# Banded attention: band applied to the exponentials by GpSimd, output bias added to the residual by GpSimd

## Chip, cores and metric

One core of one Trainium2 chip runs the whole program. The metric is the time of one execution in microseconds (us). The engines are named as in the profile: PE (matrix products; PEld is its weight load), DVE (vector), ACT (scalar, activations), POOL (GpSimd) and SP, which here only issues DMAs.

## What is computed

Four decoder layers over x of 8 batches x 256 tokens x 128 features. Each layer is `x = x + tanh(g) * attention(layernorm(x), ctx)` and then `x = x + tanh(g') * ffn(layernorm(x))`. The change touches the attention of layers 0, 2 and 3. All have 16 heads of 8 features; layers 0 and 3 are banded, layer 2 is not:

```python
scores = einsum('bhqd,bhkd->bhqk', q, k) / sqrt(8)
scores = where(abs(i - j) <= 64, scores, -inf)    # layers 0 and 3 only
ctx = einsum('bhqk,bhkd->bhqd', softmax(scores), v)
y = ctx @ Wo.T + bo
```

## The kernel before

`attention` works through U = 16 units; a unit is 8 heads of one batch. With a band, a tile of 128 queries (or keys) meets only W = 192 keys (or queries), so a head's scores are two blocks of 128x192. Every engine has its own instruction stream, written by hand as one loop over steps t and slots h = 0..7, and waits on counting semaphores. In step t and slot h PE makes two things:

- **S** (`scores`): scores of unit t, head h, queries on partitions. DVE takes the row maxima of it (`maxima`, L573), from which a shift is built and sent by DMA into a row of the stacked queries.
- **T** (`scores_t`): the transposed scores of unit t-2, head h, with the shift already in them. ACT takes the exponentials of it into the buffer `pt` (`exps`, L462).

S and T have two PSUM banks each, so PE may run two heads ahead of DVE and of ACT. In a banded layer each S and each T begins with `put_mask`: a product of the identity and a bf16 mask (0 or -1e30) over all 384 columns of the bank, to which the two score products then add.

For each group of four heads one **pv** product (`pv`, L356) multiplies the exponentials by the values. It stands two heads behind: the pv of heads 0 to 3 follows T of head 5, that of heads 4 to 7 follows T of head 1 of the next step. ACT copies its result, PE transposes it (`turn_ctx`), and DVE normalises it.

Two steps make one batch. The **even** step also carries, for a later batch, `project_qk` right after the pv of slot 5, ACT's `split_q_high` (L444) and `split_k_high`, DVE's `split_low`; and, for an earlier batch, PE's `out` in slot 6 (product with Wo, then a product of a row of ones and `bo`, L387), DVE's `finish` (L605: residual plus gate times output, then statistics), POOL's two instructions for the reciprocal deviation (L513, L515), and PE's wait for the new residual before `turn_ctx` in slot 7. `split_q_high` also waits for the DMAs that stack the parts of the batch before, which SP issues once the T products that used the same ring slot are done. POOL has nothing else to do after its memsets at the start of a layer.

Of the kernel before, what the change touches and what calls it, by code (L numbers as in the profile page):

```python
# [18 lines left out]
ALU = mybir.AluOpType  # L19
# [3 lines left out]
P = 128  # L23
# [19 lines left out]
class Chip:  # L43
# [16 lines left out]
    def sb(self, name, shape, dt=F32):  # L60
        return self.ctx.enter_context(self.nc.sbuf_tensor(name, shape, dt))
# [124 lines left out]
def attention(c, L, w, gate, window=0, rope=False, next_loads=()):  # L186
# [23 lines left out]
    (ct_in0, ct_in1, proj_q, proj_v, split_q, va_ready, stacked0, stacked1, n_ready, max_ready, shT_ready, sh_ready,  # L210
     shifted, t_ready, p_ready, pv_ready, o_ready, trT_ready, rc_ready, cn_ready, cnT_ready, cnT_copied,
     po_ready, resid, st_ready, mv_ready, rstd_ready, xn_ready, xT_ready, xnT_ready, zeroed, kf_ready, k_turned,
     v_turned) = (
        sem(n) for n in (
            "ctx_loaded0", "ctx_loaded1", "qk_projected", "v_projected", "qk_split", "v_ready", "stacked0",
            "stacked1", "scores_ready", "max_ready", "maxT_ready", "shift_ready", "shift_stacked",
            "scoresT_ready", "probs_ready", "pv_ready", "ctx_copied", "ctx_turned", "recip_ready", "ctx_normed",
            "ctxT_ready", "ctxT_copied", "out_ready", "resid_ready", "ln_stats", "ln_mv", "ln_rstd", "ln_xn",
            "ln_xT", "ln_xnT", "zeroed", "k_roped", "k_turned", "v_turned"))
    ct_in, stacked = [ct_in0, ct_in1], [stacked0, stacked1]  # L220
    with ExitStack() as own:
        sb = lambda n, s, d=F32: own.enter_context(nc.sbuf_tensor(pre + n, s, d))
# [7 lines left out]
        va = sb("va", [P, 3, TPB, H, 32])  # L230
        mx = sb("mx", [P, 2, HU, TPB])
        sh = sb("sh", [HU, 2, 2, S], F32R)
        pt = sb("pt", [P, PROBS, TPB, S])
        os_ = sb("os", [P, 2, S])
        rc = sb("rc", [P, 2, TPB, 4])
        cn = sb("cn", [P, TPB, D])
# [7 lines left out]
        with nc.Block() as block:  # L244
# [47 lines left out]
            def _(pe):  # L292
# [41 lines left out]
                def scores_t(u, h):  # L334
                    n, r = u * HU + h, u % RING
                    need(pe, p_ready, n - 1)
                    if h == 0:
                        pe.wait_ge(shifted, 32 * (u + 1))
                    if window:
                        put_mask(TPS[n % 2])  # L340
                    for t in range(TPB):
                        m = pe.matmul(TPS[n % 2][:, t * W:(t + 1) * W], KS[:, r, h, t * P:(t + 1) * P],  # L342
                                      QS[:, r, h, lo[t]:lo[t] + W], start=not window, stop=True,
                                      skip_group_check=bool(window))
                    m.then_inc(t_ready, 1)

                def pv(u, g):
                    G = 2 * u + g
                    pe.wait_ge(p_ready, 4 * (G + 1))
                    need(pe, o_ready, G)  # L350
                    pe.wait_ge(va_ready, u // 2 + 1)
                    for t in range(TPB):
                        for j in range(4):
                            n = 4 * G + j
                            h = n % H
                            m = pe.matmul(OPB[32 * j:32 * j + 32, lo[t]:lo[t] + W], va[:, u // 2 % 3, t, h, :],  # L356
                                          pt[:, n % PROBS, t, 0:W], start=(t == 0), stop=(t == 1),
                                          skip_group_check=bool(window))
                    m.then_inc(pv_ready, 1)

# [21 lines left out]
                def out(b):  # L382
                    pe.wait_ge(cnT_copied, b + 1)
                    for t in range(TPB):
                        pe.matmul(MISC[:, t * D:(t + 1) * D], cnT[:, t * P:(t + 1) * P], w["WoT"],
                                  start=True, stop=False)
                        m = pe.matmul(MISC[:, t * D:(t + 1) * D], c.ones[0:1, :], w["bo"], start=False, stop=True)  # L387
                    m.then_inc(po_ready, 1)

                def turn_ln(b):  # L390
# [46 lines left out]
            @block.scalar  # L437
            def _(act):
                def split_q_high(b):
                    act.wait_ge(proj_q, b + 1)  # L440
                    if b >= 1:
                        act.wait_ge(stacked[0], stack_loads(2 * b - 2))
                        act.wait_ge(stacked[1], stack_loads(2 * b - 1))
                    act.activation(parts[:, 0, :], PA[:, 0:S], ACT.Identity, bias=w["bq"]).then_inc(split_q, 1)  # L444

                def split_k_high(b):
                    if rope:
                        act.wait_ge(kf_ready, b + 1)
                        act.copy(parts[:, 2, :], kf[:, 2, :]).then_inc(split_q, 1)
                    else:  # L450
                        act.activation(parts[:, 2, :], PA[:, S:2 * S], ACT.Identity, bias=w["bk"]).then_inc(split_q, 1)

                def exps(u, h):
                    n = u * HU + h
                    act.wait_ge(t_ready, n + 1)
                    need(act, pv_ready, (n - PROBS) // 4 + 1)
                    src = TPS[n % 2][:, 0:TPB * W]
                    if window:
                        src = src.rearrange("p (t n) -> p t n", t=TPB)
                    else:  # L460
                        src = src.rearrange("p (t n) -> p t n", t=TPB)
                    act.activation(pt[:, n % PROBS, :, 0:W], src, ACT.Exp, scale=scale).then_inc(p_ready, 1)  # L462

                def copy_ctx(u, g):
                    G = 2 * u + g
                    act.wait_ge(pv_ready, G + 1)
                    need(act, trT_ready, G - 1)
                    act.copy(os_[:, G % 2, :], OPB[:, 0:S]).then_inc(o_ready, 1)

                def copy_normed(b):  # L470
                    act.wait_ge(cnT_ready, b + 1)
                    need(act, po_ready, b)
                    act.copy(cnT[:], MISC[:, 0:S]).then_inc(cnT_copied, 1)

                def copy_ln(b):
                    act.wait_ge(xT_ready, b + 1)
                    act.copy(c.xnT[:, TPB * b:TPB * (b + 1), :].rearrange("p t n -> p (t n)"),
                             MISC[:, 0:S]).then_inc(xnT_ready, 1)

                for s, all_loads in w["loaded"]:  # L480
                    act.wait_ge(s, all_loads)
                split_q_high(0)
                split_k_high(0)
                for t in range(U + 6):
                    T, T3 = 0 <= t - 2 < U, 0 <= t - 3 < U
                    b4, b5 = (t - 4) // 2, (t - 5) // 2
                    for h in range(HU):
                        if T:
                            exps(t - 2, h)
                        if h == 1 and T3:  # L490
                            copy_ctx(t - 3, 1)
                        if h == 2 and t % 2 == 1 and 0 <= b5 < B:
                            copy_ln(b5)
                        if h == 4 and t % 2 == 0 and 0 <= b4 < B:
                            copy_normed(b4)
                        if h == 5 and t % 2 == 0 and t // 2 + 1 < B:
                            split_q_high(t // 2 + 1)
                        if h == 6 and t % 2 == 0 and t // 2 + 1 < B:
                            split_k_high(t // 2 + 1)
                        if h == 5 and T:  # L500
                            copy_ctx(t - 2, 0)

            @block.gpsimd
            def _(g):
                c.clear_spent(g)

                g.memset(QS[:, 0].bitcast(F32), 0.0).then_inc(q_cleared, 1)
                g.memset(va[:], 1.0).then_inc(zeroed, 1)
                for r in range(1, RING):
                    g.memset(QS[:, r].bitcast(F32), 0.0).then_inc(q_cleared, 1)  # L510
                for b in range(B):
                    g.wait_ge(mv_ready, 2 * (b + 1))
                    g.tensor_scalar(ve[:], mv[:, :, 1], LN_EPS, None, ALU.add).then_inc(rstd_ready, 1)  # L513
                    g.wait_ge(rstd_ready, 2 * b + 1)
                    g.tensor_tensor(rstd[:], ve[:], c.mhalf[:, 0:TPB], ALU.pow).then_inc(rstd_ready, 1)  # L515

            @block.vector
            def _(v):
# [82 lines left out]

                def finish(b):
                    v.wait_ge(po_ready, b + 1)
                    xs = c.x[:, TPB * b:TPB * (b + 1), :].rearrange("p t n -> p (t n)")
                    v.scalar_tensor_tensor(xs, MISC[:, 0:S], gate, xs, ALU.mult, ALU.add).then_inc(resid, 1)  # L605
                    v.wait_ge(resid, b + 1)
# [1032 lines left out]
def program(nc, a, out):  # L1639
    with ExitStack() as ctx:  # L1640
# [31 lines left out]
        att0.load("bq", [P, 1], col(a["L0_bq"]))  # L1672
        att0.load("bk", [P, 1], col(a["L0_bk"]))
        att0.load("bv", [P, D], wide("L0_bv"))
        att0.load("bo", [1, D], row(a["L0_bo"]))
        att0["mask"] = mask

        experts0 = Weights("experts0")
# [21 lines left out]

        att2 = Weights("att2")
        att2.load_all("L2_", square("WqT", "WkT", "WkTs", "WoT", "WvT", "WvTs"))
        att2.load("bo", [1, D], row(a["L2_bo"]))
        att2.load("cosT", [P, S], a["rope_cosT"])
        att2.load("sinT", [P, S], a["rope_sinT"])
        att2.load("cs", [P, 2, TPB, D], a["rope_cs"])
# [12 lines left out]

        att3 = Weights("att3")  # L1720
        att3.load_all("L3_", square("WqT", "WvT", "WoT"))
        att3.load("bo", [1, D], row(a["L3_bo"]))
        att3.update(WkT=att3["WqT"], bq=0.0, bk=0.0, bv=None, mask=mask)

        gate_att = lambda layer: c.gates_t[:, layer:layer + 1]
# [96 lines left out]
```

## Time and profile before

| | before |
|---|---|
| runs (three) | 1730.53, 1728.05, 1729.63 us; median 1729.63 us |
| profiled execution, first to last instruction | 1728.5 us, granted clock 0.925 |
| PE busy | 1517.0 us (88%) |
| DVE, ACT, POOL busy | 953.8, 796.1, 278.5 us |
| attention of layers 0 and 3, about | 30 to 230 us and 1310 to 1510 us of the span |

The profiled execution's span is what the trace shows of its own time; the median of the runs, which holds what lies around the span too, is 1.1 us above it. Busy shares are means over stages with different limits; what matters here is what PE, ACT and POOL wait for inside the attention stages.

### The profile page before, as it was taken

What the parts mean: (1) busy time and instruction counts of PE and PEld (TensorE: products, weight loads), DVE (VectorE), ACT (ScalarE), POOL (GpSimd) and SP (SyncE); (2) the same over time, 40 slices, a digit from 0 to 9 for tenths busy, and PEclk for the clock granted to TensorE, in tenths of its full rate; (3) what the DMA queues carried; (4) which work ended last, traced back from release to release, by engine and by line L of the source; (5) the groups of instructions that cost most, each with busy time, mean ns of one, the idle gap of its engine ahead of it and who ended that gap; (6) DMA issues with size and microseconds to landing.
All of it is one profiled execution on the core that took longest, in us unless ns stands there. A gap on an engine that the chain in (4) does not pass through costs nothing. (4 is left out here: it accounts for less than half of the span.)

```text
span 1728.5 us, 30960 instructions
## 1 busy us (share of the span) xinstructions
PE 1517.0 (88%) x11180; PEld 1274.0 (74%) x11180; DVE 953.8 (55%) x2770; ACT 796.1 (46%) x1922; POOL 278.5 (16%) x328
## 2 busy tenths in 40 slices
PE   1899978995999999995568998899994999899999
PEld 1788755894788888873346666799994888689998
DVE  4666644455778887867767875422125667441111
ACT  1344533202777777755325555344440445543333
POOL 4000010011444444434400001000002000010000
PEclk9899979896999999996769998799997999889999
DMA  6332100002000000000052220000002222000000
GB/s 197 55 47 44 22 1 1 1 1 107 4 5 5 5 4 2 1 2 1 8 142 48 45 39 2 1 1 1 1 1 42 48 50 44 4 1 7 7 7 7
DMA packets 35782, 43.61 MB, mean 25 GB/s; under 512 B 6748, under 2 KB 32944, under 8 KB 34992
## 3 DMA queue, kind: packets, MB, share of 16 engines
q1 hardware_dynamic: 35632, 41.63, 11.7%
q8 instruction: 92, 1.51, 0.4%
q14 instruction: 58, 0.48, 0.1%
HBM read 20.31 MB, written 1.05 MB: 12 GB/s over the span
## 5 line engine op out<-in xcount | busy, mean ns | idle before, releaser
L1018 DVE SCALAR_TENSOR_TENSOR x_res<-bank,F_gates,x_res 128x128 f32<-128x128 f32 x384 | 108.1, 344 | 352.1 <-PE bank L769 351.9
L573 DVE TENSOR_REDUCE L_mx<-bank 128x2 f32<-128x384 f32 (+1 forms) x384 | 222.6, 595 | 114.0 <-PE bank L329 110.4
L462 ACT ACTIVATE L_pt<-bank 128x384 f32<-128x384 f32 (+1 forms) x384 | 199.2, 527 | 174.0 <-PE bank L342 171.9
L329 PE MATMUL bank<-L_k_stack,L_q_stack 128*128 128x192 f32 (+1 forms) x768 | 200.1, 347 | 20.0 <-DMA L_k_stack<-L_parts 13.6
L769 PEld LDWEIGHTS bank<-place_early,F_ht 128*128 128x128 f32 x1792 | 206.7, 192 | 3.1
L843 ACT ACTIVATE F_ht<-bank,experts_b 128x512 f32<-128x512 f32 x176 | 117.6, 688 | 197.6 <-PE bank L740 197.5
L769 PE MATMUL bank<-place_early,F_ht 128*128 128x128 f32 x1792 | 206.9, 275 | 0.0
L318 PE MATMUL bank<-window_mask,identb 128*128 128x384 bf16 x512 | 176.1, 344 | 30.2 <-DMA L_k_stack<-L_parts 23.4
L342 PE MATMUL bank<-L_q_stack,L_k_stack 128*128 128x192 f32 (+1 forms) x768 | 181.4, 320 | 0.4 <-ACT L_pt L462 0.2
L329 PEld LDWEIGHTS bank<-L_k_stack,L_q_stack 128*128 128x128 f32 x768 | 141.4, 206 | 40.1 <-DVE L_mx L573 19.4
L1538 POOL TENSOR_SCALAR L_pn<-L_pn,L_rs 128x256 f32<-128x256 f32 x128 | 138.6, 1083 | 192.2 <-DVE L_rs L1560 189.4
L738 PE MATMUL bank<-F_xh,F_wh 128*128 128x512 f32 x304 | 133.3, 439 | 4.6 <-ACT F_ht L843 4.6
L342 PEld LDWEIGHTS bank<-L_q_stack,L_k_stack 128*128 128x128 f32 x768 | 134.7, 197 | 3.4 <-ACT L_pt L462 2.1
L843 ACT ACTIVATE F_ht<-bank 128x512 f32<-128x512 f32 x128 | 76.2, 598 | 120.3 <-PE bank L740 114.7
L1494 ACT ACTIVATE L_pn<-bank,L_nm 128x256 f32<-128x256 f32 x256 | 119.4, 474 | 23.4 <-DVE L_nm L1583 23.4
L739 PE MATMUL bank<-F_xl,F_wh 128*128 128x512 f32 x304 | 124.1, 408 | 0.0
L740 PE MATMUL bank<-F_xh,F_wl 128*128 128x512 f32 x304 | 123.9, 408 | 0.0
L769 PEld LDWEIGHTS bank<-place_middle,F_ht 128*128 128x128 f32 x1024 | 119.5, 192 | 2.5
L769 PE MATMUL bank<-place_middle,F_ht 128*128 128x128 f32 x1024 | 119.7, 275 | 0.0
L1583 DVE TENSOR_REDUCE L_nm<-bank 128x2 f32<-128x512 f32 x128 | 87.6, 685 | 19.9 <-PE bank L1370 18.8
L513 POOL TENSOR_SCALAR L_ve<-L_mv 128x2 f32<-128x2 f32 x24 | 5.3, 222 | 553.2 <-DVE L_mv L611 553.2
L318 PEld LDWEIGHTS bank<-window_mask,identb 128*128 128x128 bf16 x512 | 50.0, 98 | 58.5 <-DMA L_k_stack<-L_parts 19.8
(272 smaller groups left out, 2852.0 us busy)
## 6 DMA issues: line engine op xcount, KB each, us to landing
L_q_stack<-L_parts SPq DMA_DIRECT2D x144, 64.0 KB
L_k_stack<-L_parts SPq DMA_DIRECT2D x144, 64.0 KB
L_ct<-in_ctxT SPq DMA_DIRECT2D x32, 128.0 KB, 2.9
place_early<-in_F_W SPq DMA_DIRECT2D x2, 2048.0 KB, 10.4
place_middle<-in_F_W SPq DMA_DIRECT2D x2, 2048.0 KB
place_early<-in_F_W SPq DMA_DIRECT2D x1, 1536.0 KB
L_q_stack<-L_sh SPq DMA_DIRECT2D x96, 8.0 KB
x_res<-in_x SPq DMA_DIRECT2D x4, 256.0 KB, 3.8
```

Of the source, the lines that this page charges most:

```text
L318: pe.matmul(bank[:, 0:TPB * W], c.identb[:], w["mask"][:].rearrange("p t n -> p (t n)"), start=True, stop=False, skip_group_check=True)
L329: m = pe.matmul(NPS[n % 2][:, t * W:(t + 1) * W], QS[:, r, h, t * P:(t + 1) * P], KS[:, r, h, lo[t]:lo[t] + W], start=not window, stop=Tru ...
L342: m = pe.matmul(TPS[n % 2][:, t * W:(t + 1) * W], KS[:, r, h, t * P:(t + 1) * P], QS[:, r, h, lo[t]:lo[t] + W], start=not window, stop=Tru ...
L462: act.activation(pt[:, n % PROBS, :, 0:W], src, ACT.Exp, scale=scale).then_inc(p_ready, 1)
L573: v.tensor_reduce(mx[:, u % 2, h, :], NPS[n % 2][:, 0:TPB * W].rearrange("p (t n) -> p t n", t=TPB), AX.X, ALU.max).then_inc(max_ready, 1)
L738: pe.matmul(UB[n % 4][:, :], wh[:, cols], xh[:, q, :], start=True, stop=False)
L739: pe.matmul(UB[n % 4][:, :], wh[:, cols], xl[:, q, :], start=False, stop=False)
L740: pe.matmul(UB[n % 4][:, :], wl[:, cols], xh[:, q, :], start=False, stop=True).then_inc(up_ready, 1)
L769: m = pe.matmul(YB[n % 2][:, t * D:(t + 1) * D], ht[:, k % HR, f, t * P:(t + 1) * P], w["W2"][:, (x * FT + f) * D:(x * FT + f + 1) * D], s ...
L843: act.activation(ht[:, k % HR, f, :], UB[n % 4][:, :], act_f, bias=b).then_inc(h_ready, 1)
L1494: act.activation(pn[:, n % 4, t, :], NPS[n % 2][:, t * S:(t + 1) * S], ACT.Exp, bias=nm[:, n % 4, t:t + 1], accum_out=sm[:, n % 4, t:t + 1 ...
L1538: g.tensor_scalar(pn[:, n % 4, 0, :], pn[:, n % 4, 0, :], rs[:, n % 4, 0:1], None, ALU.mult).then_inc(norm0_ready, 1)
```

## The change

Four things change in `attention`.

1. T products carry no mask any more; S products keep theirs. After ACT's exponentials of a head, POOL runs two `affine_select` over the outer 127 columns of both blocks: `band_far` zeroes those past the band on one side, `band_near` on the other. POOL's order is far(n), near(n-1), far(n+1), near(n), and pv waits for the near selects of its four heads.
2. `out` has no product for the bias. POOL multiplies the bias, now loaded over 128 partitions, by the gate, and adds it to the residual of all 8 batches before its loop; `finish` waits for that. This holds for layers 0, 2 and 3.
3. `pt` holds 8 heads of 384 columns instead of 6 of 512 in banded layers.
4. POOL's two instructions for a batch's deviation move into its loop, after slot 6's selects of the even step.

```diff
+    probs_done = banded if window else p_ready
+    PR = 8 if window else PROBS
-        pt = sb("pt", [P, PROBS, TPB, S])
+        pt = sb("pt", [P, PR, TPB, W])
...
-                    if window:
-                        put_mask(TPS[n % 2])
                     for t in range(TPB):
...
-                                      QS[:, r, h, lo[t]:lo[t] + W], start=not window, stop=True,
-                                      skip_group_check=bool(window))
+                                      QS[:, r, h, lo[t]:lo[t] + W], start=True, stop=True)
...
-                    pe.wait_ge(p_ready, 4 * (G + 1))
+                    pe.wait_ge(probs_done, 4 * (G + 1))
...
-                        m = pe.matmul(MISC[:, t * D:(t + 1) * D], c.ones[0:1, :], w["bo"], start=False, stop=True)
...
+                g.tensor_scalar(w["bo"], w["bo"], gate, None, ALU.mult).then_inc(gated_bias, 1)
+                g.wait_ge(gated_bias, 1)
                 for b in range(B):
+                    xs = c.x[:, TPB * b:TPB * (b + 1), :]
+                    g.tensor_tensor(xs, xs, w["bo"].rearrange("p (a d) -> p a d", a=1).broadcast_to([P, TPB, D]),
+                                    ALU.add).then_inc(biased, 1)
+
+                def band_far(n):
+                    g.wait_ge(p_ready, n + 1)
+                    far = pt[:, n % PR, :, WINDOW + 1:W]
+                    g.affine_select(out=far, in_=far, compare_op=ALU.is_ge, fill=0.0, base=-1,
+                                    pattern=[[WINDOW, TPB], [-1, P - 1]], channel_multiplier=1).then_inc(far_cut, 1)
+
+                def band_near(n):
+                    g.wait_ge(far_cut, n + 1)
+                    near = pt[:, n % PR, :, 0:P - 1]
+                    g.affine_select(out=near, in_=near, compare_op=ALU.is_ge, fill=0.0, base=WINDOW,
+                                    pattern=[[-WINDOW, TPB], [1, P - 1]], channel_multiplier=-1).then_inc(banded, 1)
...
+                for t in range(U + 6):
+                    b4 = (t - 4) // 2
+                    for h in range(HU):
+                        n = (t - 2) * HU + h
+                        if window and 0 <= n < U * HU:
+                            band_far(n)
+                        if window and 0 <= n - 1 < U * HU:
+                            band_near(n - 1)
+                        if h == 6 and t % 2 == 0 and 0 <= b4 < B:
+                            rstds(b4)
...
                     v.wait_ge(po_ready, b + 1)
+                    v.wait_ge(biased, b + 1)
...
-        att0.load("bo", [1, D], row(a["L0_bo"]))
+        att0.load("bo", [P, D], wide("L0_bo"))
```

On PE, at slot 5 of a step of layer 0, the last S and T before a pv stood so (`L_pt` holds the exponentials, `L_va` the values):

```order
L318 MATMUL bank<-window_mask,identb 128x384 [waits L0_max_ready]
L329 MATMUL bank<-L_k_stack,L_q_stack 128x192 x2
L318 MATMUL bank<-window_mask,identb 128x384 [waits L0_probs_ready]
L342 MATMUL bank<-L_q_stack,L_k_stack 128x192 x2
L356 MATMUL bank<-L_pt,L_va 32x192 [waits L0_v_ready,L0_ctx_copied,L0_probs_ready]
L356 MATMUL bank<-L_pt,L_va 32x192 x7
```

With the change the same place reads:

```order
L320 MATMUL bank<-window_mask,identb 128x384 [waits L0_max_ready]
L331 MATMUL bank<-L_k_stack,L_q_stack 128x192 x2
L342 MATMUL bank<-L_q_stack,L_k_stack 128x192 [waits L0_probs_ready]
L342 MATMUL bank<-L_q_stack,L_k_stack 128x192
L355 MATMUL bank<-L_pt,L_va 32x192 [waits L0_v_ready,L0_ctx_copied,L0_probs_banded]
L355 MATMUL bank<-L_pt,L_va 32x192 x7
```

T has lost its mask row, and the pv, at the same place, waits for POOL's semaphore instead of ACT's.

On POOL, after the memsets of layer 0, two batches' deviations stood directly behind each other:

```order
L510 MEMSET L_q_stack 128x2048 x3
L513 TENSOR_SCALAR L_ve<-L_mv 128x2 [waits L0_ln_mv]
L515 TENSOR_TENSOR L_rstd<-L_ve,mhalf 128x2 [waits L0_ln_rstd]
L513 TENSOR_SCALAR L_ve<-L_mv 128x2 [waits L0_ln_mv]
L515 TENSOR_TENSOR L_rstd<-L_ve,mhalf 128x2 [waits L0_ln_rstd]
```

With the change the first deviation stands here, in an even step:

```order
L517 AFFINE_SELECT L_pt<-L_pt 128x2x127 [waits L0_probs_ready]
L523 AFFINE_SELECT L_pt<-L_pt 128x2x127 [waits L0_probs_far_cut]
L528 TENSOR_SCALAR L_ve<-L_mv 128x2 [waits L0_ln_mv]
L530 TENSOR_TENSOR L_rstd<-L_ve,mhalf 128x2 [waits L0_ln_rstd]
L517 AFFINE_SELECT L_pt<-L_pt 128x2x127 [waits L0_probs_ready]
L523 AFFINE_SELECT L_pt<-L_pt 128x2x127 [waits L0_probs_far_cut]
```

The rows above the deviation are far of head 6 and near of head 5, those below it far of head 7 and near of head 6: the selects of later heads stand behind the deviation, which waits for DVE.

## Rows read from the trace of the kernel before

**Rows 1.** The page's part 1: busy time, share and instructions of each engine.

```profile
PE 1517.0 (88%) x11180; PEld 1274.0 (74%) x11180; DVE 953.8 (55%) x2770; ACT 796.1 (46%) x1922; POOL 278.5 (16%) x328
```

**Rows 2.** Windows of one batch, layer 0: length, busy of each engine, granted clock, DMA.

```profile
113.00:134.00 21.00, 20.72 (x194) 17.20 (x192) 14.39 (x44) 10.49 (x24) 0.89 (x2) 1.00 0.31 48
```

**Rows 3.** Timeline, layer 0, PE and ACT: start, us, engine, line, operation.

```profile
100.69 0.34 PE L318 MATMUL bank<-window_mask,identb 128*128 128x384 bf16 x1
...
101.07 0.34 PE L318 MATMUL bank<-window_mask,identb 128*128 128x384 bf16 x1
...
101.27 0.49 ACT L462 ACTIVATE L_pt<-bank 128x384 f32<-128x384 f32 x1 [0.53 <-PE bank L342]
```

**Rows 4.** Timeline, layer 2 (no mask), PE.

```profile
935.54 0.40 PE L342 MATMUL bank<-L_q_stack,L_k_stack 128*128 128x256 f32 x2
935.78 0.38 PE L373 MATMUL bank<-ident,L_os 128*128 128x128 f32 x2
```

**Rows 5.** Timeline, layer 0, PE at a probability-value product.

```profile
102.14 0.86 PE L356 MATMUL bank<-L_pt,L_va 128*32 128x192 f32 x16
...
102.93 0.34 PE L318 MATMUL bank<-window_mask,identb 128*128 128x384 bf16 x1
```

**Rows 6.** Timeline, layer 0, an even step: SP, PE, ACT, POOL.

```profile
91.81 0.23 POOL L513 TENSOR_SCALAR L_ve<-L_mv 128x2 f32<-128x2 f32 x1 [53.89 <-DVE L_mv L611]
...
100.29 0.65 SPq L263 DMA_DIRECT2D L_q_stack<-L_parts  x1
...
107.34 0.70 PE L300 MATMUL bank<-xnT,att_WqT 128*128 128x256 f32 x2
...
108.31 0.33 PE L318 MATMUL bank<-window_mask,identb 128*128 128x384 bf16 x1
...
109.19 0.47 ACT L444 ACTIVATE L_parts<-bank,att_bq 128x256 fp32r<-128x256 f32 x1 [2.04 <-DMA L_q_stack<-zrow]
...
109.39 0.48 PE L387 MATMUL bank<-att_bo,ones 1*128 1x128 f32 x2
...
109.81 0.50 ACT L462 ACTIVATE L_pt<-bank 128x384 f32<-128x384 f32 x1
...
112.12 0.44 PE L373 MATMUL bank<-ident,L_os 128*128 128x128 f32 x2
...
112.95 0.22 POOL L513 TENSOR_SCALAR L_ve<-L_mv 128x2 f32<-128x2 f32 x1 [20.11 <-DVE L_mv L611]
...
113.26 0.71 POOL L515 TENSOR_TENSOR L_rstd<-L_ve,mhalf 128x2 f32<-128x2 f32 x1
```

**Rows 7.** POOL by line: ns min/median/max of L130, L1634; then busy us, mean ns.

```profile
L130 POOL TENSOR_SCALAR_AFFINE_SELECT ident<-ones x1: 292/292/292, 1.3 to 1.3; 128x128 f32<-128x128 f32 x1
...
L1634 POOL TENSOR_SCALAR_AFFINE_SELECT window_mask<-window_mask x4: 345/369/394, 8.3 to 9.9; 128x192 bf16<-128x192 bf16 x4
...
L1538 POOL TENSOR_SCALAR L_pn<-L_pn,L_rs 128x256 f32<-128x256 f32 x128 | 138.6, 1083 | 192.2 <-DVE L_rs L1560 189.4
```

**Rows 8.** Timeline, layer 0: first and last probability-value product.

```profile
65.92 0.86 PE L356 MATMUL bank<-L_pt,L_va 128*32 128x192 f32 x16
...
218.78 0.86 PE L356 MATMUL bank<-L_pt,L_va 128*32 128x192 f32 x16 [0.36 <-ACT L_pt L462]
```

**Rows 9.** Timeline, layer 2: the residual and what PE waits for.

```profile
947.67 0.48 DVE L605 SCALAR_TENSOR_TENSOR x_res<-bank,gates_t,x_res 128x256 f32<-128x256 f32 x1
...
948.20 0.44 PE L373 MATMUL bank<-ident,L_os 128*128 128x128 f32 x2 [0.47 <-DVE x_res L605]
```

**Rows 10.** Windows of 4 us, layer 2.

```profile
1014.00:1018.00 4.00, 2.52 (x16) 1.56 (x20) 3.86 (x17) 1.19 (x2) 0.93 (x2) 0.83 0.30 61
1018.00:1022.00 4.00, 4.00 (x27) 2.89 (x20) 2.93 (x6) 1.23 (x3) 0.00 (x0) 0.50 0.42 49
```

**Rows 11.** Timeline, SP's queue at the start: two weight loads.

```profile
6.44 0.43 SPq L122 DMA_DIRECT2D att_bv<-in_L_bv  x1
6.92 0.34 SPq L122 DMA_DIRECT2D att_bo<-in_L_bo  x1
```

More of the change, by code:

```diff
@@ L212, in attention @@
      po_ready, resid, st_ready, mv_ready, rstd_ready, xn_ready, xT_ready, xnT_ready, zeroed, kf_ready, k_turned,
-     v_turned) = (
+     v_turned, far_cut, banded, gated_bias, biased) = (
         sem(n) for n in (
@@ L218, in attention @@
             "ctxT_ready", "ctxT_copied", "out_ready", "resid_ready", "ln_stats", "ln_mv", "ln_rstd", "ln_xn",
-            "ln_xT", "ln_xnT", "zeroed", "k_roped", "k_turned", "v_turned"))
+            "ln_xT", "ln_xnT", "zeroed", "k_roped", "k_turned", "v_turned", "probs_far_cut", "probs_banded", "gated_bias", "biased"))
+    probs_done = banded if window else p_ready
+    PR = 8 if window else PROBS
     ct_in, stacked = [ct_in0, ct_in1], [stacked0, stacked1]
@@ L356, in pv @@
                             m = pe.matmul(OPB[32 * j:32 * j + 32, lo[t]:lo[t] + W], va[:, u // 2 % 3, t, h, :],
-                                          pt[:, n % PROBS, t, 0:W], start=(t == 0), stop=(t == 1),
+                                          pt[:, n % PR, t, :], start=(t == 0), stop=(t == 1),
                                           skip_group_check=bool(window))
@@ L384, in out @@
                     for t in range(TPB):
-                        pe.matmul(MISC[:, t * D:(t + 1) * D], cnT[:, t * P:(t + 1) * P], w["WoT"],
-                                  start=True, stop=False)
-                        m = pe.matmul(MISC[:, t * D:(t + 1) * D], c.ones[0:1, :], w["bo"], start=False, stop=True)
+                        m = pe.matmul(MISC[:, t * D:(t + 1) * D], cnT[:, t * P:(t + 1) * P], w["WoT"],
+                                      start=True, stop=True)
                     m.then_inc(po_ready, 1)
@@ L455, in exps @@
                     act.wait_ge(t_ready, n + 1)
[L456 to L462, printed above, removed]
+                    need(act, pv_ready, (n - PR) // 4 + 1)
+                    src = TPS[n % 2][:, 0:TPB * W].rearrange("p (t n) -> p t n", t=TPB)
+                    act.activation(pt[:, n % PR, :, :], src, ACT.Exp, scale=scale).then_inc(p_ready, 1)
                 def copy_ctx(u, g):
@@ L510, in _, with rstds @@
                     g.memset(QS[:, r].bitcast(F32), 0.0).then_inc(q_cleared, 1)
+                for s, all_loads in w["loaded"]:
+                    g.wait_ge(s, all_loads)
+                g.tensor_scalar(w["bo"], w["bo"], gate, None, ALU.mult).then_inc(gated_bias, 1)
+                g.wait_ge(gated_bias, 1)
                 for b in range(B):
+                    xs = c.x[:, TPB * b:TPB * (b + 1), :]
[11 more added lines that the diff above has]
+                                    pattern=[[-WINDOW, TPB], [1, P - 1]], channel_multiplier=-1).then_inc(banded, 1)
+                def rstds(b):
                     g.wait_ge(mv_ready, 2 * (b + 1))
@@ L1702, in program @@
         att2.load_all("L2_", square("WqT", "WkT", "WkTs", "WoT", "WvT", "WvTs"))
-        att2.load("bo", [1, D], row(a["L2_bo"]))
+        att2.load("bo", [P, D], wide("L2_bo"))
         att2.load("cosT", [P, S], a["rope_cosT"])
@@ L1721, in program @@
         att3.load_all("L3_", square("WqT", "WvT", "WoT"))
-        att3.load("bo", [1, D], row(a["L3_bo"]))
+        att3.load("bo", [P, D], wide("L3_bo"))
         att3.update(WkT=att3["WqT"], bq=0.0, bk=0.0, bv=None, mask=mask)
```

## Prediction

> **What bounds the kernel now.** The page shows PE busy for 88% of the span and POOL for 16% [rows 1], a mean over very different stages, so I go to the banded stages alone. The windows of one batch there show PE busy 20.72 of 21.00 us at the full granted clock, DVE 14.39, ACT 10.49 and POOL 0.89 [rows 2]. PE is the bound by that view, with little to spare on the chain beside it: POOL's instruction for a batch comes every 112.95 - 91.81 = 21.14 us [rows 6], and the timeline of an even step shows what sets this. SP starts stacking at 100.29, ACT waits for the last of these DMAs until 109.19, its next exponentials start at 109.81, and PE's transpose at 112.12 waits for the residual that comes out of the same chain [rows 6]. So two things run side by side: PE's own work, and in even steps a chain DMA, ACT, DVE, PE. Work taken from PE pays in full in odd steps only.
>
> **What the masks are worth.** A T with mask takes from 100.69 to 101.07, 0.38 us [rows 3]; a T of layer 2, which has none, 0.24, though its products have 256 columns and not 192 [rows 4]. A mask is worth 0.14 us, and 128 of them go in each banded layer: 18 us of PE work. The S beside it keeps its mask, 0.38.
>
> **What the wait costs.** The pv now waits for near(n) of its last head, and POOL runs far(n+1) before near(n). far(n+1) needs the exponentials of head n+1, whose T stands only one S and one T (0.62 us) ahead of pv. From the issue end of a T to the start of its exponentials are 101.27 - 101.07 = 0.20 us, and the exponentials take 0.49 [rows 3]; a hand-over through a semaphore is 0.09 (L513 ends at 113.17, L515 starts at 113.26) [rows 6]. So with selects of A us each, near(n) is done 0.20 + 0.49 + 0.09 + 2A + 0.09 = 0.87 + 2A after that T: PE stands still at every one of the 32 pvs of a layer, even with an idle POOL.
>
> It gets longer because POOL then starves. After a pv is released, the next T follows the pv (102.93 - 102.14 = 0.79 us [rows 5]) and an S. POOL has by then finished what it had; it starts again with the exponentials of that T and has six selects to do before the next release. An interval from one release to the next is therefore 0.79 + 0.38 + 0.24 + 0.20 + 0.49 + 0.09 + 6A + 0.09 = 2.28 + 6A.
>
> **A.** No row shows this select. The nearest are the same operation over 128 columns of f32, 292 ns, and over 192 of bf16, 345 to 394, mean 369 [rows 7]. From 292 and the mean: 77 / 64 = 1.20 ns a column, so 254 columns take 292 + 126 x 1.20 = 443 ns. I take A = 0.44. The lowest of the four gives 0.83 ns and A = 0.40, the highest 1.59 and 0.49; if each block costs what an instruction costs, 2 x 292 = 0.58; the far end is a select as slow as POOL's scaling of 256 columns, 1.08 [rows 7].
>
> The Trainium skill's "GPSIMD Engine Reference" (section 4.1, Engine selection) calls one-input work on this engine roughly line-rate; at its 1.2 GHz that is an estimate of 0.83 ns a column, the lowest row's slope, and the sum below would be 1756 us. The Trainium skill's same page (section 7, Performance pitfalls) gives 2.03 cycles an element for loops that compare and select, unless unrolled; that is an estimate of 1.69 ns a column, A near 0.51, and about 1795 us. The mean row lies between.
>
> **The sum.** With A = 0.44 an ordinary interval is 2.28 + 2.64 = 4.92 us. The one of an even step from the pv of slot 5 on is longer. After pv (0.79) come the projections (108.31 - 107.34 = 0.97), so ACT can split at 0.79 + 0.97 + 0.20 = 1.96. The DMAs for that split take 109.19 - 100.29 = 8.90 us from the end of the step before; by the same intervals the split comes 9.8 us after it, so they are hidden. From the split to the exponentials of head 6 are 0.62, and from there to the end of L515 113.97 - 109.81 = 4.16 [rows 6]. Only then come far 7, near 6, far 0, near 7: 0.62 + 4.16 + 1.96 + 4 x 0.44 + 0.09 = 8.59. PE, which waits only for the residual (112.12 - 109.81 = 2.31 after head 6's exponentials begin) and then has two S and T (1.24) and two transposes (about 0.6), would be there at 2.58 + 4.15 = 6.7, 1.9 us earlier: what is late next is POOL, with four selects queued behind a deviation that waits for DVE. A batch takes 3 x 4.92 + 8.59 = 23.35 us against 21.14.
>
> Over a layer there are 31 intervals from the first pv to the last: 20 ordinary ones (98.4); step 2's, without deviation, 2.58 + 0.49 + 0.09 + 2.64 + 0.09 = 5.9; five of 8.59 (43.0); step 14's, without projections, about 6.6; and in steps 16 and 17, where S is gone, 4.5, 6.2, 4.5 and 4.1. That is 173.2 us, against 218.78 - 65.92 = 152.9 [rows 8]: 20 longer. The first pv I leave where it is: five masks earlier, two selects later. 171 selects lie on this path, so 0.01 us of A is 1.7 us a layer.
>
> The bias product of `out` is a pair of 0.48 us twice a batch [rows 6]. In a full even step nothing on the chain waits for it: the residual waits behind ACT's and DVE's splits, and PE waits for the residual, in layer 2 too (DVE's L605 at 947.67, PE's wait ends at 948.20 [rows 9]). It counts in step 14 and 16 (done above) and in the last batch of each layer, about 1 us each, and in layer 2 about 2.5 in all. POOL's eight adds of the bias, at most as dear as its 1.08 us scaling, lie in the 53.89 us that POOL idles before its first deviation [rows 6]; uncovered they would cost 9 us a layer. The larger `pt` frees buffers that nothing waits for. Three bias loads grow to the shape of L0_bv, whose issue takes 0.43 against 0.34 [rows 11]: 0.3 us on SP's queue at the start.
>
> Then the clock. In layer 2 a stretch with PE busy 2.52 of 4 us was followed by one at 0.50 [rows 10], the lower of its two levels. The even step's long interval leaves PE idle for about a third. I take one fall for every third of the 14 long intervals, each costing the doubled pv, S and T (1.4 us): 6 us.
>
> Sum: 2 x (20.4 - 1) - 2.5 + 0.3 + 6 = +42.6, on the profiled span of 1728.5, plus the 1.1 us by which the median of the runs stands above it: **1772 us**.
>
> **Rivals.**
> - The clock falls in all 14 long intervals: 14 us more, 1786. For it: rows 10; against it: the other stretches of layer 2 like that one kept their clock.
> - The selects are much slower, a fixed cost for each block or slower still: 342 x 0.14 = 48 us more, 1820, and 1990 at 1.08. The two-dimensional pattern speaks for it; the two select rows, both cheap, against it.
> - No change: with A near 0.33 the 36 us without clock are gone. Both select rows put A at 0.40 or more.
> - Faster, about 1700: POOL keeps up, so that PE finds the exponentials banded. Then odd steps lose eight masks, 8 x 0.14 = 1.1 us a batch, even ones stay on the DMA chain, and with the last steps and the bias a layer gains some 14 us. The point from which this holds is 0.87 + 2A under the 0.62 to 0.95 us that PE needs from that T to its pv: A of 0.04. No row comes near; it needs the program order not to bind as I read it.
>
> **How the numbers follow.** About 0.2% is what a measurement of this kernel tells from no change. My forecast, A between 0.40 and 0.49 with no falls to twice those of the sum, 1752 to 1795: 0.57. Clock falls everywhere: 0.13. Slow selects: 0.13. No change: 0.08. Faster: 0.09. So slower 0.83, same 0.08, faster 0.09. The range 1732 to 1820 leaves out faster, part of no change and the dearer half of slow selects, some 2 in 10; the forecast's own is 1752 to 1795.
>
> **What would show it.** Select rows of 0.40 to 0.49; L528 every 23 to 24 us in layer 0; pv's wait put down to POOL at nearly every group, 1 to 2 us each; PE busy near 17 of 23 us in a batch; layer 2 within 3 us of before. I would be wrong if pv did not wait, if selects were under 0.33 or over 0.55, or if PE ran for long at the lower clock.

## The result and the profile after

| | before | after |
|---|---|---|
| median of 4 runs each, same chip | 1728.84 us | 1748.97 us (1746.45 to 1752.91) |
| ratio, 95% interval | | 1.0126 [1.0099, 1.0153] |
| profiled execution, granted clock | 1728.5 us, 0.925 | 1744.7 us, 0.922 |

The kernel before has here, beside the three runs shown above, a fourth of 1721.92 us. The change costs 20 us by the medians and 22 us by the ratio. The forecast was slower, 1772; the measured time is inside the range of 1732 to 1820 and 3 us under the narrower one, 1752 to 1795, that the forecast calls its own. About half of the forecast loss came.

The page's part 1 of the changed kernel, beside [rows 1]: PE has 54 us less to do, POOL 210 more.

```profile
PE 1462.7 (84%) x10828; PEld 1222.2 (70%) x10828; DVE 951.5 (55%) x2770; ACT 796.7 (46%) x1922; POOL 488.2 (28%) x867
```

One batch of layer 0 by windows, beside [rows 2] (length, busy PE, PEld, DVE, ACT, POOL, clock): a batch is 22 us, and PE has work for 17.8 of them.

```profile
113.00:135.00 22.00, 17.81 (x174) 14.38 (x174) 14.47 (x43) 10.15 (x24) 12.72 (x34) 1.00 0.26 45
```

PE's waits (waiting instruction, what for, us in all, times, longest) say where the rest went: 62 of the 64 pvs wait for the near select.

```profile
PE bank L355 <- POOL L_pt L523: 54.0, 62, 2.5
```

The selects by line (x count, busy us, mean ns, idle before), and the timeline of an ordinary interval, the one that ends with the pv at 105.23:

```profile
L517 POOL TENSOR_SCALAR_AFFINE_SELECT L_pt<-L_pt 128x254 f32<-128x254 f32 x256 | 105.0, 410 | 148.1 <-ACT L_pt L456 147.7
L523 POOL TENSOR_SCALAR_AFFINE_SELECT L_pt<-L_pt 128x254 f32<-128x254 f32 x256 | 104.9, 410 | 0.0
```

```profile
100.81 0.86 PE L355 MATMUL bank<-L_pt,L_va 128*32 128x192 f32 x16 [0.82 <-POOL L_pt L523]
...
101.97 0.39 PE L342 MATMUL bank<-L_q_stack,L_k_stack 128*128 128x192 f32 x2
102.20 0.34 PE L320 MATMUL bank<-window_mask,identb 128*128 128x384 bf16 x1
...
102.96 0.41 POOL L517 TENSOR_SCALAR_AFFINE_SELECT L_pt<-L_pt 128x254 f32<-128x254 f32 x1 [1.48 <-ACT L_pt L456]
...
103.32 0.41 POOL L523 TENSOR_SCALAR_AFFINE_SELECT L_pt<-L_pt 128x254 f32<-128x254 f32 x1
...
103.68 0.41 POOL L517 TENSOR_SCALAR_AFFINE_SELECT L_pt<-L_pt 128x254 f32<-128x254 f32 x1
...
104.04 0.41 POOL L523 TENSOR_SCALAR_AFFINE_SELECT L_pt<-L_pt 128x254 f32<-128x254 f32 x1
...
104.40 0.41 POOL L517 TENSOR_SCALAR_AFFINE_SELECT L_pt<-L_pt 128x254 f32<-128x254 f32 x1
...
104.77 0.41 POOL L523 TENSOR_SCALAR_AFFINE_SELECT L_pt<-L_pt 128x254 f32<-128x254 f32 x1
...
105.23 0.86 PE L355 MATMUL bank<-L_pt,L_va 128*32 128x192 f32 x16 [0.64 <-POOL L_pt L523]
```

Six selects between the first exponentials after a pv and the next pv, as forecast, and POOL idle for 1.48 us ahead of them. But each select begins 0.36 us after the one ahead of it, though it lasts 0.41: what counts on the path is 0.36, and the prediction had 0.44. The interval, 100.81 to 105.23, is 4.42 us; 2.28 + 6 x 0.36 gives 4.44.

The long interval of an even step, ending at 117.96:

```profile
109.65 0.86 PE L355 MATMUL bank<-L_pt,L_va 128*32 128x192 f32 x16 [0.38 <-POOL L_pt L523]
...
114.59 0.44 PE L372 MATMUL bank<-ident,L_os 128*128 128x128 f32 x2 [0.92 <-DVE x_res L632]
...
115.42 0.22 POOL L528 TENSOR_SCALAR L_ve<-L_mv 128x2 f32<-128x2 f32 x1 [1.80 <-DVE L_mv L638]
...
115.73 0.71 POOL L530 TENSOR_TENSOR L_rstd<-L_ve,mhalf 128x2 f32<-128x2 f32 x1
...
116.41 0.41 POOL L517 TENSOR_SCALAR_AFFINE_SELECT L_pt<-L_pt 128x254 f32<-128x254 f32 x1
...
117.96 0.86 PE L355 MATMUL bank<-L_pt,L_va 128*32 128x192 f32 x16 [1.14 <-POOL L_pt L523]
```

It runs from 109.65 to 117.96, 8.31 us, where 6.83 + 4 x 0.36 gives 8.27, and has the parts foretold: POOL idle until DVE's statistics, the deviation, four selects, then the pv.

### The profile page after: what moved, and what is told of

It is laid out like the page before. It is cut to its first block and busy times, and to the rows that moved or that the text cites. A ratio compares the mean times of both kernels' runs of the same rounds, so it can differ in the third digit from the quotient of the medians.

```text
span 1744.7 us, 30827 instructions
## 1 busy us (share of the span) xinstructions
PE 1462.7 (84%) x10828; PEld 1222.2 (70%) x10828; DVE 951.5 (55%) x2770; ACT 796.7 (46%) x1922; POOL 488.2 (28%) x867
## 5 line engine op out<-in xcount | busy, mean ns | idle before, releaser
L342 PE MATMUL bank<-L_q_stack,L_k_stack 128*128 128x192 f32 (+1 forms) x768 | 156.6, 289 | 1.0 <-DMA L_q_stack<-L_sh 0.4
L517 POOL TENSOR_SCALAR_AFFINE_SELECT L_pt<-L_pt 128x254 f32<-128x254 f32 x256 | 105.0, 410 | 148.1 <-ACT L_pt L456 147.7
L355 PE MATMUL bank<-L_pt,L_va 128*32 128x192 f32 (+1 forms) x1536 | 92.6, 360 | 54.8 <-POOL L_pt L523 54.0
L342 PEld LDWEIGHTS bank<-L_q_stack,L_k_stack 128*128 128x128 f32 x768 | 121.0, 199 | 8.2 <-issue 3.7
L320 PE MATMUL bank<-window_mask,identb 128*128 128x384 bf16 x256 | 89.7, 350 | 32.4 <-DMA L_k_stack<-L_parts 23.5
## 6 DMA issues: line engine op xcount, KB each, us to landing
place_early<-in_F_W SPq DMA_DIRECT2D x2, 2048.0 KB, 10.4
```

## Experiments

Ratios are to the kernel before on the same chip; each experiment had 4 to 12 runs, the kernel before 25 beside the first four experiments below and 11 beside the other three, on another chip. Theory: the pv waits because of the **order** of POOL's instructions (near(n) behind far(n+1), selects behind a deviation). Rival: POOL has too much **work**.

**Near directly behind far.**

```diff
-                        if window and 0 <= n - 1 < U * HU:
-                            band_near(n - 1)
+                            band_near(n)
```

> The changed kernel, but POOL runs near(n) directly behind far(n); as many selects, each near now waits for the select right before it. Order theory (pv waits because near(n) stands behind far(n+1), whose exponentials come late, and because POOL starves and then has six selects to do): the ordinary interval from pv to pv falls from 4.43 to about 4.05 us, the long one of the even step from 8.3 to about 7.8 until the stacking DMAs bind it, a batch from 22.2 to about 20.9; about 20 us less than the changed kernel, 1729. Work theory (POOL's selects cost what they cost, whatever their order): no gain, 1749 or a little more for the semaphore waits between the two selects.

Measured: 0.9986 [0.9972, 1.0001], 1723.8 us against 1726.5. With as many selects in another order the loss against the kernel before is gone. The band part is still not free: the bias part alone is at 0.9937 (below), so about 8 us of band loss remain. Ordinary pvs of layer 0 come every 3.93 to 3.98 us, where 4.05 was expected, and most of their rows show no wait. The long interval did not fall to 7.8 as expected: it is 8.66 us, 0.35 more than in the changed kernel, and is left with the residual and 0.53 us of POOL:

```profile
108.76 0.86 PE L355 MATMUL bank<-L_pt,L_va 128*32 128x192 f32 x16
...
114.66 0.44 PE L372 MATMUL bank<-ident,L_os 128*128 128x128 f32 x2 [1.88 <-DVE x_res L631]
...
117.42 0.86 PE L355 MATMUL bank<-L_pt,L_va 128*32 128x192 f32 x16 [0.53 <-POOL L_pt L523]
```

**Deviation one slot later.**

```diff
-                        if h == 6 and t % 2 == 0 and 0 <= b4 < B:
+                        if h == 7 and t % 2 == 0 and 0 <= b4 < B:
```

> The changed kernel, but POOL's two instructions for the deviation stand behind the selects of slot 7 instead of slot 6, so far 7 and near 6 go ahead of them. Order theory: the long interval shortens by two selects, 0.72 us, in 14 even steps, of which the stacking DMAs take back some; 5 to 10 us less than the changed kernel, about 1741. Work theory: no gain, 1749.

Measured: 1.0095 [1.0078, 1.0111], 1742.4 us. The ordinary interval stays at 4.43, the long one falls from 8.31 to 7.56, 0.75 where 0.72 was expected. So the place of the deviation is one part of the loss, 5 to 7 us of it:

```profile
110.63 0.86 PE L355 MATMUL bank<-L_pt,L_va 128*32 128x192 f32 x16 [0.39 <-POOL L_pt L523]
...
118.19 0.86 PE L355 MATMUL bank<-L_pt,L_va 128*32 128x192 f32 x16 [0.42 <-POOL L_pt L523]
```

**Both.**

> Both moves: near(n) directly behind far(n), and the deviation behind slot 7's selects. Order theory: the last near of the even step is then done before the deviation starts, the long interval is what PE and the DMA chain need (about 7.6), a batch about 19.9 us against 21.1 of the kernel before; about 1715, faster than both kernels. Work theory: 1749.

Measured: 0.996 [0.9944, 0.9975], 1719.6 us, faster than both kernels as expected. The parts came out otherwise than expected: batches of layer 0 up to the fifth deviation take 20.58 us in the mean and not 19.9, and the first long interval is 7.05, but the later ones are 7.87 to 8.88 and not 7.6. Waits of pv for POOL are 10.4 us in all:

```profile
PE bank L372 <- DVE x_res L631: 22.2, 18, 2.2
...
PE bank L355 <- POOL L_pt L523: 10.4, 20, 1.8
```

PE's wait for the residual was 15.2 us in the changed kernel:

```profile
PE bank L372 <- DVE x_res L632: 15.2, 18, 1.4
```

The chain DMA, ACT, DVE, PE of even steps is late next, as the rival "faster" had it.

**Narrow selects** over the outermost 32 columns of each side; the rest of the band is left unmasked under T.

```diff
-                    far = pt[:, n % PR, :, WINDOW + 1:W]
+                    far = pt[:, n % PR, :, W - 32:W]
...
-                    near = pt[:, n % PR, :, 0:P - 1]
+                    near = pt[:, n % PR, :, 0:32]
```

> The changed kernel in its own order, with selects over the outermost 32 columns of each block only, so 64 instead of 254 columns (it leaves out the rest of the band). A select should take about 0.23 us, 0.18 from start to start. Order theory: ordinary intervals are then bound by the hand-over from the T before, about 4.1 us, the long one about 7.6 plus the stacking DMAs; a batch near 20.5 to 21, about 1728, so that a quarter of the select work still leaves most of the loss against a kernel without waits. Work theory: 342 selects on the path at 0.18 us less each, 62 us less, 1690.

Measured: 1.0014 [1.0002, 1.0026], 1729.0 us. A select of 64 columns begins 0.19 or 0.20 us after the one ahead of it and lasts 0.24:

```profile
107.43 0.24 POOL L517 TENSOR_SCALAR_AFFINE_SELECT L_pt<-L_pt 128x64 f32<-128x64 f32 x1 [0.17 <-ACT L_pt L456]
107.63 0.24 POOL L523 TENSOR_SCALAR_AFFINE_SELECT L_pt<-L_pt 128x64 f32<-128x64 f32 x1
```

With selects of half the time the changed kernel gains 19 to 20 us, a third of the 58 that work would give (342 x 0.17), and less than the 24 that the new order gives with full selects. Ordinary intervals of layer 0 are 4.04 or 4.05 us, close to the 4.1 expected, and the time is that of the order theory, 1728. This run alone is a weak test: the kernel with near directly behind far shows that an ordinary interval needs 3.93 to 3.98 us when no pv waits, so the 58 could not come in full. It is the change of order, with as many selects of the same size, that speaks against the amount of work as the cause.

**Far twice**, the second behind near of the head before.

```diff
-                            band_far(n)
+                            band_far(n, False)
                         if window and 0 <= n - 1 < U * HU:
                             band_near(n - 1)
+                        if window and 0 <= n < U * HU:
+                            band_far(n, True)
...
```

> The changed kernel with every far select done a second time, behind near of the head before; the output is unchanged. This adds 256 selects, 92 us of POOL work at 0.36. Theory (selects stand in line between a T and the next pv): two more in an ordinary interval (4.44 to 5.16 us), one more in the long one, so about 18 us a layer, 36 in all: 1785, a ratio near 1.033. Rival (POOL idles 148 us ahead of the far selects, and the second ones fall into that idle time, only the hand-overs count): the changed kernel's 1749, a ratio near 1.013.

Measured: 1.0347 [1.0328, 1.0365], 1787.8 us; the theory gave 1.033. The ordinary interval is 5.15 or 5.16 us, as worked out (here L525 is near; it waits for the second far of its head):

```profile
104.44 0.86 PE L355 MATMUL bank<-L_pt,L_va 128*32 128x192 f32 x16 [1.13 <-POOL L_pt L525]
...
109.59 0.86 PE L355 MATMUL bank<-L_pt,L_va 128*32 128x192 f32 x16 [1.37 <-POOL L_pt L525]
...
114.75 0.86 PE L355 MATMUL bank<-L_pt,L_va 128*32 128x192 f32 x16 [1.11 <-POOL L_pt L525]
...
123.38 0.86 PE L355 MATMUL bank<-L_pt,L_va 128*32 128x192 f32 x16 [1.52 <-POOL L_pt L525]
```

The long one is 8.63 (114.75 to 123.38), where 8.27 + 0.36 gives 8.63. Of the four selects that an interval gained, the two that stand between its first T and its pv cost their 0.36 us in full; the other two fall into POOL's wait, whose idle time ahead of the far selects goes from 148.1 to 96.6 us.

**Bias part alone** on the kernel before.

```diff
-                                  start=True, stop=False)
-                        m = pe.matmul(MISC[:, t * D:(t + 1) * D], c.ones[0:1, :], w["bo"], start=False, stop=True)
+                                  start=True, stop=True)
...
+                    g.tensor_tensor(xs, xs, w["bo"].rearrange("p (a d) -> p a d", a=1).broadcast_to([P, TPB, D]),
+                                    ALU.add).then_inc(biased, 1)
```

> The kernel before with only the bias part of the change: the masks stay, no select runs. Theory (the prediction's term, -1 in each banded layer, -2.5 in layer 2, +0.3 for the loads): 4 us under before, a ratio near 0.998. Rival (nothing on the path waits for the bias product, or the eight adds come late): 1.000 or above, with waits of L613 put down to POOL's adds in the second case.

Measured: 0.9937 [0.9924, 0.995], 1715.3 us against 1727.5: 11 to 12 us, three times the 4 expected. From the first deviation to the last a layer is shorter by 4.96, 4.87 and 4.45 us (layers 0, 2, 3). In layer 0, 4.2 of it lie in the last three batches (1.01, 1.02, 2.17), where no split stands ahead of the residual. In the last one, before, four products alternate, nearly all at the lower clock (granted 0.50 from 222 us on):

```profile
222.24 0.80 PE L385 MATMUL bank<-att_WoT,L_cnT 128*128 128x128 f32 x2 [0.46 <-ACT L_cnT L473]
...
222.97 0.79 PE L387 MATMUL bank<-att_bo,ones 1*128 1x128 f32 x2
...
223.69 0.80 PE L385 MATMUL bank<-att_WoT,L_cnT 128*128 128x128 f32 x2
...
224.42 0.79 PE L387 MATMUL bank<-att_bo,ones 1*128 1x128 f32 x2
...
225.25 0.48 DVE L605 SCALAR_TENSOR_TENSOR x_res<-bank,gates_t,x_res 128x256 f32<-128x256 f32 x1 [4.11 <-PE bank L387]
```

With the bias on POOL, the same place:

```profile
221.84 0.94 PE L385 MATMUL bank<-att_WoT,L_cnT 128*128 128x128 f32 x4 [0.46 <-ACT L_cnT L472]
...
222.82 0.48 DVE L613 SCALAR_TENSOR_TENSOR x_res<-bank,gates_t,x_res 128x256 f32<-128x256 f32 x1 [1.93 <-PE bank L385]
```

From the first product to the residual 3.01 us became 0.98. The two are not at the same clock: here the clock is at 1.00 until 222 us and at 0.59 in the next microsecond. How much of the 2 us is the missing products and how much the clock isn't separated.

**Band part alone**: the changed kernel with the bias product back on PE.

```diff
+                        m = pe.matmul(MISC[:, t * D:(t + 1) * D], c.ones[0:1, :], w["bo"], start=False, stop=True)
...
-                    g.tensor_tensor(xs, xs, w["bo"].rearrange("p (a d) -> p a d", a=1).broadcast_to([P, TPB, D]),
-                                    ALU.add).then_inc(biased, 1)
```

> The changed kernel with the bias product back on PE and no adds on POOL: only the band part. If the two parts add up, it is as far above the changed kernel as the bias part alone is below the one before: about 4 us, 1753, a ratio near 1.015. Rival (in the changed kernel the product would stand in PE's waits for POOL and cost nothing): that of the changed kernel, 1.0126.

Measured: 1.0204 [1.0188, 1.0219], 1761.3 us; the 1753 expected went by a bias part of 4 us. The parts add up: 1.0204 x 0.9937 = 1.0140, inside the interval of the changed kernel. Band +35, bias -11.

## Why the prediction was right, and where it was off

**Mechanism.** Right, by its own steps: a T without mask takes 0.23 us (101.97 to 102.20) and not 0.38, the pv waits at nearly every group, POOL starves and does six selects in an ordinary interval and four behind the deviation in the long one. With far done twice the intervals grew by what these steps give; with near directly behind far the ordinary ones fell, and with the deviation later the long ones. "L528 every 23 to 24 us" and "PE busy near 17 of 23" came as 22 and 17.8 of 22. Two signs did not come: the waits of pv, "1 to 2 us each", are 0.87 in the mean (54.0 over 62), and layer 2, "within 3 us of before", is 4.3 us shorter from its first to its last deviation (134.91 against 139.20).

**A is the term that was mis-sized.** "I take A = 0.44" took the duration of a row as the distance from one select to the next. Duration was 0.41 (0.94 ns a column above the 292 ns of [rows 7], not 1.20), distance 0.36. With the sum's 342 selects on the path the 0.08 us are 27 us: 1772 becomes 1745, beside 1749 measured. That 1745 lies so near is in part luck: errors of opposite sign met, since the bias below took more off than the sum had and what the sum left out put it back. The size of A also is why the rival "no change" was put too far off: its A of 0.33 was 0.03 from the truth, not 0.11. The Trainium skill's "GPSIMD Engine Reference" (section 4.1, Engine selection), with its roughly line-rate one-input work, gave an estimate of A = 0.40; the measured duration of 0.41 agrees. The Trainium skill's same page gives 2.03 cycles an element for loops that compare and select (section 7, Performance pitfalls for Q7 kernels), an estimate of 1.69 ns a column. The measured 0.94 shows that this select isn't priced like that.

**The bias was the second.** "About 1 each" was for the last batch of a banded layer; the two batches ahead of it, steps 14 and 16, stand without the product in the sum of the intervals ("done above"). The experiment shows 1 us in each of these two, which its own expectation of 4 us had left out. Mis-sized were the last batch, 2.2 us where the clock is down, and layer 2, 4.9 us and not 2.5. The eight adds are covered, as foretold: 5.49 us from 39.01, POOL then idle until 62. At the start the loads were mis-sized too: the first projection begins at 30.66 before, at 31.32 after and at 33.27 with the bias alone, where 0.3 was forecast; it waits for the context's DMA each time. SP issues that DMA at 28.28, 28.68 and 29.71, and the projection begins 2.38, 2.64 and 3.56 us after that, so the issue comes later and the wait behind it is longer. All seven kernels with the wide loads begin between 31.32 and 33.60, the two without at 30.66 and 30.88; why the delay is as large as it is stays open.

**The clock** term was put in the wrong place. No long interval of layers 0 and 3 lost it: windows of 4 us there, such as the first row here, stay at 1.00. Behind the first pv of layer 0 it fell once, at the end of the layer, where the trace of before falls too, but now with pvs still to come:

```profile
92.00:96.00 4.00, 2.04 (x18) 1.57 (x19) 3.90 (x16) 0.98 (x2) 2.50 (x7) 1.00 0.29 62
...
220.00:224.00 4.00, 1.43 (x14) 1.09 (x18) 1.85 (x10) 1.09 (x3) 3.40 (x10) 0.79 0.02 4
224.00:228.00 4.00, 3.91 (x24) 2.75 (x16) 0.49 (x3) 2.06 (x5) 1.65 (x5) 0.50 0.00 0
```

The last two intervals are 5.55 and 4.68 us, where the sum had 4.5 and 4.1 before A is put right. With near directly behind far the clock did fall in the midst of layer 0, around 82 to 87, 158 to 162 and 178 to 182 us, and an interval there took 4.88 us (84.34 to 89.22) in place of 3.93 to 3.98: this order gave part of its gain back to the clock, as the term had feared for the changed kernel.

**What the sum left out** it got back elsewhere. From first to last pv layer 0 takes 166.3 us:

```profile
67.36 0.86 PE L355 MATMUL bank<-L_pt,L_va 128*32 128x192 f32 x16 [0.83 <-POOL L_pt L523]
...
233.67 1.51 PE L355 MATMUL bank<-L_pt,L_va 128*32 128x192 f32 x16 [1.65 <-POOL L_pt L523]
```

The formula with A = 0.36 gives 173.2 - 171 x 0.08 = 159.5. Of the 6.8 us between, 1.4 are the first interval, which also carries projections (5.87, not 4.44); 0.42 in each of six intervals behind a long one (4.84) is PE's turn of the normalised batch and of the context, which stand among the S and T of that interval; 1.0 is in the five long intervals, where the stacking DMAs bound after all in some (8.77 in one, where ACT's split at 134.12 waits 2.32 us for them); the rest, some 2 us, I put down to the end, at the lower clock. Layer 3 takes 163.3 us by the same measure.

**The faster kernels.** Both moves together beat the kernel before, and the bias alone beats it most (1715 us). The band on POOL, in the best order tried, adds nothing to that: in layer 0 its batches up to the fifth deviation average 20.58 us against 20.92 with masks and the bias on POOL, but its last three take 48.97 against 46.17. 18 us of mask products are gone from PE in each layer, and in this best order only 1.4 of them show as time, in those four batches (4 x 0.34): even steps end on the residual, and the last steps on POOL and the clock.

## What to carry to other kernels

Moving work to an idle engine pays only if its result comes in time: count the instructions that stand between the producer and the consumer on the new engine, since here each of these was paid in full, though that engine was busy for only 28% of the span. Read the distance from start to start of back-to-back instructions, not their duration, when a row of them makes a path. Split a change into its parts before judging it: here one part gained 11 us and the other lost 35, and two orders of the same instructions differ by 24 us.

## What the runs showed of the hardware

- By their rows, independent selects on POOL overlap by about 0.05 us: 0.41 long and 0.36 apart at 254 columns, 0.24 and 0.19 at 64. In the kernel with near directly behind far of the same head, near begins 0.47 after far and the next head's far 0.37 after that; so the interleaved order saves POOL some 0.1 us a head, and costs PE the wait for it.

```profile
103.84 0.41 POOL L517 TENSOR_SCALAR_AFFINE_SELECT L_pt<-L_pt 128x254 f32<-128x254 f32 x1
104.31 0.41 POOL L523 TENSOR_SCALAR_AFFINE_SELECT L_pt<-L_pt 128x254 f32<-128x254 f32 x1
104.68 0.41 POOL L517 TENSOR_SCALAR_AFFINE_SELECT L_pt<-L_pt 128x254 f32<-128x254 f32 x1
```

- PE's clock fell in the midst of layer 0 in the kernel with both moves, behind 1.84 us in which PE stood still for the residual; two longer stands of the same kernel, 2.17 and 2.10 us, kept the full clock:

```profile
112.94 0.44 PE L372 MATMUL bank<-ident,L_os 128*128 128x128 f32 x2 [1.84 <-DVE x_res L631]
...
134.35 0.44 PE L372 MATMUL bank<-ident,L_os 128*128 128x128 f32 x2 [2.17 <-DVE x_res L631]
...
154.87 0.44 PE L372 MATMUL bank<-ident,L_os 128*128 128x128 f32 x2 [2.10 <-DVE x_res L631]
```

The windows of 4 us around the first of these, where the clock fell (full until 113 us, the lower level from 113.5 on):

```profile
108.00:112.00 4.00, 3.09 (x22) 2.69 (x22) 0.94 (x2) 1.88 (x5) 1.33 (x4) 1.00 0.06 8
112.00:116.00 4.00, 3.06 (x18) 2.57 (x21) 3.90 (x17) 0.86 (x2) 2.67 (x7) 0.66 0.23 50
```

So the length of such a stand doesn't tell here whether the clock falls; what does is left open.
